# Token mixing as a difference, a second split product, and a new order in the loop of a macaron block kernel

## The chip, the cores and the metric

The kernel runs on one core of a Trainium2 chip. Its time is the device time of one execution in microseconds (us). The kernel before takes 679.93 us, the median of three runs (679.33 to 680.65).

## The reference

The input `x` is 8 sequences of 1024 tokens with 256 channels, all float32. Three sublayers follow one another, each on the layer norm of its input: a half-weighted RWKV channel-mix FFN (FFN 1), a causal linear attention with its own layer norm behind it, and the same FFN again (FFN 2):

```python
def ffn(x, W_r, W_k, W_v, mu_r, mu_k):
    x_prev = concatenate([zeros(B, 1, C), x[:, :-1, :]], axis=1)
    xr = mu_r * x + (1.0 - mu_r) * x_prev
    xk = mu_k * x + (1.0 - mu_k) * x_prev
    r = sigmoid(xr @ W_r.T)
    k_act = square(relu(xk @ W_k.T))
    return r * (k_act @ W_v.T)

x = x + 0.5 * ffn(layernorm(x), ...)
x = x + attention(layernorm(x), ...)     # elu(q)+1, elu(k)+1, cumulative k v^T, output product, layer norm
x = x + 0.5 * ffn(layernorm(x), ...)
```

## The kernel before

**Tiling.** One step is 128 tokens of two sequences at once (a pair, `p` in the code): 4 pairs of sequences by 8 tiles of tokens give 32 steps (k = 0 to 31). The FFN's mixed operands and K lie with the channels on the partitions, in two halves (`ci`) of 128 channels, so that a tile is 128 x 512 float32: two halves by two sequences by 128 tokens.

**Stages of a step in an FFN.** ACT normalises x into `h` (`normalise`). TensorE transposes it into one PSUM bank, `bank_T` (`ffn_T`), which FFN 1, the attention and FFN 2 share. `previous_part` on ACT then makes `f.w`: for xk and for xr, the transposed tile times (1 - mu), written one token to the right, with a carried column ahead of it. `mix` on DVE adds mu times the tile that still lies in `bank_T`. TensorE multiplies: K (`ffn_K`, from xk, into `bank_K`), R (`ffn_R`, from xr, into `bank_R`) and V (`ffn_V`, into `bank_V`). ACT makes relu and square of K (`k_relu`, `k_square`) and the tanh of R (`r_tanh`), DVE multiplies the gate (`gate`), and POOL adds the residual (`x1_sum`, `x3_sum`). `bank_T` is free for the next transposes when both mixes are through (`mixed_f1`, `mixed_f2`).

**Split products.** A float32 product of 128 x 256 shows in the trace as two MATMUL rows; R of one step is 8 rows. Where `split_steps` allows, an operand is kept as a float32r high part (`high_part`, ACT) and a float32r low part (`low_part`, POOL), and the product is three products of parts (`split_products`, line 421), 12 rows for a step. Before, that holds for R of FFN 1 in steps 7 to 31 and V of FFN 1 in steps 7 to 30. All else goes through `products`, line 414.

**Order.** Every engine has a program of its own, written out by hand: `fill`, a `body` in a hardware loop over iterations 8 to 31 (24 passes), and `drain`. `stage(work, lag, ...)` in the body does `work` for step i - lag. Engines meet through semaphores that count steps. In `ffn_K(k, q, f, left, d)` and the like, `left(k + d)` waits until the contents that were in the PSUM bank have been read. The engines' bodies of one number don't run at one time: DVE's pass is about one TensorE pass behind, which is why the same step has another lag there. SP's queue (loads, stores, and the placing of v) has its own loop, and no change touches it.

The TensorE body runs: transposes of the attention's output, V of FFN 1, output product, T of FFN 1, K of FFN 2, transpose of k, R of FFN 2, K of FFN 1, T of attention, V of FFN 2, kv, q, states' growth, attention chunks, scores, T of FFN 2, R of FFN 1.

Of the kernel before, what the change touches and what calls it, by code (L numbers as in the profile page):

```python
# [15 lines left out]
def macaron_program(nc, x, Wq, bq, Wk, bk, Wv, bv, Wc, We, Wo, bo, gamma, beta, W_r, W_k, W_v, mu_r, mu_k, out):  # L16
# [31 lines left out]
    with ctx:  # L48
# [27 lines left out]
        omur, omuk = sb("omur", P, CI), sb("omuk", P, CI)  # L76
# [14 lines left out]
        def ffn_buffers(n):  # L91
# [5 lines left out]
            f.w = sb(f"{n}_w", P, 2, CI, 2, P + 1)  # L97
            f.carry = sb(f"{n}_carry", P, NT + 1, 2 * CI * 2)
# [5 lines left out]
                   ("stats", "mv", "veps", "rstd", "nmr", "h", "hTp", "w", "carry", "xk", "xr",  # L104
# [12 lines left out]
        f2.split = {}  # L117
        f2.split_steps = {}
# [72 lines left out]
        mu_ready = sem("mu_ready")  # L191
# [162 lines left out]
        def _(pe):  # L354
# [89 lines left out]
            def mixed_f1(k):  # L444
                evacuated(f1.s["xk"], k)
                evacuated(f1.s["xr"], k)

            def mixed_f2(k):
                evacuated(f2.s["xk"], k)
                evacuated(f2.s["xr"], k)  # L450
# [226 lines left out]
            def fill():  # L677
# [98 lines left out]
                k_transpose(5, 1, A_out, -1)  # L776
# [7 lines left out]
                ffn_R(2, 0, f2, q_out, 3)  # L784
                ffn_K(7, 1, f1, relu_f2, -5)
# [11 lines left out]
            def body(stage):  # L797
# [75 lines left out]
        def _(act):  # L873
# [112 lines left out]
            def fill():  # L986
                normalise_x(0, 0)
                previous_part(0, 0, f1, psT1)
# [4 lines left out]
                previous_part(1, 1, f1, psT1)  # L993
# [6 lines left out]
                previous_part(2, 0, f1, psT1)  # L1000
# [5 lines left out]
                previous_part(3, 1, f1, psT1)  # L1006
# [14 lines left out]
                previous_part(4, 0, f1, psT1)  # L1021
# [14 lines left out]
                previous_part(0, 0, f2, psT2)  # L1036
# [3 lines left out]
                previous_part(5, 1, f1, psT1)  # L1040
# [12 lines left out]
                previous_part(1, 1, f2, psT2)  # L1053
# [3 lines left out]
                previous_part(6, 0, f1, psT1)  # L1057
# [13 lines left out]
                previous_part(2, 0, f2, psT2)  # L1071
# [3 lines left out]
                previous_part(7, 1, f1, psT1)  # L1075
# [4 lines left out]
                high_part(7, 1, f1, "xr", "rp")  # L1080
                evacuate_h2T(6, 0)

            def body(stage):
                stage(r_tanh, 6, f2)
                stage(k_relu, 1, f1)
                stage(k_square, 1, f1)
                stage(block_diagonal_k, 3)
                stage(high_part, 1, f1, "ka", "vp")
                stage(normalise_x2, 5)
                stage(exp_k, 2)  # L1090
                stage(mask_v, 2)
                stage(previous_part, 5, f2, psT2)
                stage(evacuate_output, 4)
                stage(r_tanh, 1, f1)
                stage(normalise_x, 0)
                stage(exp_q, 2)
                stage(previous_part, 0, f1, psT1)
# [4 lines left out]
                stage(high_part, 0, f1, "xr", "rp")  # L1102

            def drain():
                k_relu(31, 1, f1)
                r_tanh(26, 0, f2)
# [4 lines left out]
                previous_part(27, 1, f2, psT2)  # L1111
# [12 lines left out]
                previous_part(28, 0, f2, psT2)  # L1124
# [9 lines left out]
                previous_part(29, 1, f2, psT2)  # L1134
# [5 lines left out]
                previous_part(30, 0, f2, psT2)  # L1140
# [4 lines left out]
                previous_part(31, 1, f2, psT2)  # L1145
# [8 lines left out]
        def _(dve):  # L1154
            v = nc.vector

            def mixing_factors():

                dve.wait_ge(mu_loaded, MU_ALL)
                v.tensor_scalar(omuk[:], muk[:], -1.0, 1.0, ALU.mult, ALU.add)  # L1160
                v.tensor_scalar(omur[:], mur[:], -1.0, 1.0, ALU.mult, ALU.add).then_inc(mu_ready, 1)
# [212 lines left out]
            def fill():  # L1374
                x_statistics(0, 0)
                x_statistics(1, 1)
                mix(0, 0, f1, psT1, "xr", 1, mur, "rp")
# [6 lines left out]
                x_statistics(3, 1)  # L1384
                mix(1, 1, f1, psT1, "xk", 0, muk, "kp")
# [6 lines left out]
                x_statistics(4, 0)  # L1392
                mix(2, 0, f1, psT1, "xr", 1, mur, "rp")
# [6 lines left out]
                k_feature(0, 0)  # L1400
                mix(3, 1, f1, psT1, "xk", 0, muk, "kp")
# [13 lines left out]
                x1_statistics(3, 1)  # L1415
                mix(4, 0, f1, psT1, "xk", 0, muk, "kp")
# [15 lines left out]
                k_bias(3, 1)  # L1432
                mix(0, 0, f2, psT2, "xr", 1, mur, "rp")
# [6 lines left out]
                q_bias(3, 1)  # L1440
                mix(5, 1, f1, psT1, "xr", 1, mur, "rp")
# [10 lines left out]
                mask_state(3, 1)  # L1452
                mix(1, 1, f2, psT2, "xk", 0, muk, "kp")
# [7 lines left out]
                x1_statistics(5, 1)  # L1461
                mix(6, 0, f1, psT1, "xk", 0, muk, "kp")
# [12 lines left out]
                k_feature(5, 1)  # L1475
# [3 lines left out]
            def body(stage):  # L1479
                stage(mix, 6, f2, psT2, "xk", 0, muk, "kp")  # L1480
                stage(mix, 6, f2, psT2, "xr", 1, mur, "rp")
# [4 lines left out]
                stage(mix, 1, f1, psT1, "xr", 1, mur, "rp")  # L1486
                stage(y_statistics, 5)
# [344 lines left out]
```

## Time and profile before

| | |
|---|---|
| median of three runs | 679.93 us |
| the profiled execution | 677.85 us |
| its span | 676.1 us |
| PE busy | 657.7 us (97%) |
| DVE busy | 513.1 us (76%) |
| ACT busy | 465.2 us (69%) |
| POOL busy | 428.3 us (63%) |
| DMA | mean 35 GB/s |

The span goes from the first to the last instruction that was profiled; the execution's own time is 1.75 us longer. PE is TensorE's matmul side, PEld its weight loads, which overlap with it. A line such as L414 is a line of the code above, and many stages share one.

### The profile page before, as it was taken

The page shows a single profiled execution, that of the slowest core. Times are in us where ns is not written, and L with a number is a line of the kernel's source. Part 1 is how long each engine was busy: PE and PEld are TensorE (multiplying, and loading weights), DVE is VectorE, ACT ScalarE, POOL GpSimd, SP SyncE. Part 2 cuts the span into 40 slices and gives each one's busy share as a digit, 9 for nine tenths or more (in the row PEclk, how much of TensorE's full clock was granted, in tenths as well). Part 3 has the DMA queues.
Part 4 walks back from the last instruction along what each step waited for, and adds up shares of the span by engine and source line. Part 5 has one row for each costly group of instructions (what it writes and reads, how often), then busy time and mean ns, then how long its engine had stood idle before and what let it go on. Part 6 is the DMA issues. An engine that isn't in the chain of part 4 may idle for free.

```text
span 676.1 us, 29289 instructions
## 1 busy us (share of the span) xinstructions
PE 657.7 (97%) x11335; PEld 584.2 (86%) x11335; DVE 513.1 (76%) x1458; ACT 465.2 (69%) x1172; POOL 428.3 (63%) x755
## 2 busy tenths in 40 slices
PE   8799999999899999999999999999999999999997
PEld 7688788888899899999989999998999999988775
DVE  4657757887788888788888878888787888867773
ACT  4566666686677787777778777777777777765523
POOL 4834545675767676776767667766766776665331
PEclk9989999999999999999999999999999999999999
DMA  6110100111110111111011111101111111000201
GB/s 178 59 18 9 12 10 20 32 37 39 41 25 21 37 37 38 39 39 37 10 36 37 37 39 39 39 11 33 37 37 39 39 39 24 21 22 21 59 2 47
DMA packets 64681, 23.56 MB, mean 35 GB/s; under 512 B 46592, under 2 KB 64640, under 8 KB 64640
## 3 DMA queue, kind: packets, MB, share of 16 engines
q1 hardware_dynamic: 63936, 22.83, 13.9%
q8 instruction: 28, 0.46, 0.3%
q10 hardware_dynamic: 704, 0.16, 0.1%
q14 instruction: 13, 0.11, 0.1%
HBM read 12.36 MB, written 10.62 MB: 34 GB/s over the span
## 4 chain that ended last, share of the span: by engine, by line
PE 93%; issue 2%; DVE 2%; POOL 1%; ACT 1%; DMA 1%; SPq 0%; DVEq 0%; POOLq 0%; ACTq 0%
PE bank_K L414 16%; PE bank_R L414 10%; PE bank_V L414 9%; PE bank_R L589 9%; PE bank_B L414 8%; PE bank_T L501 7%; PE bank_R L421 5%; PE bank_B L628 5%; PE bank_V L421 5%; PE bank_A L622 5%; PE bank_A L414 4%; PE bank_B L657 4%; PE bank_K L606 2%; PE bank_B L501 2%; DMA wr_raw<-in_L_ffn_W_r_dram 1%
## 5 line engine op out<-in xcount | busy, mean ns | idle before, releaser
L414 PE MATMUL bank_K<-f_xk,wkT 128*128 128x256 f32 x512 | 122.8, 383 | 2.3 <-DVE f_xk L1251 2.3
L913 ACT ACTIVATE f_w<-bank_T,omuk 128x256 f32<-128x256 f32 x128 | 53.7, 471 | 88.3 <-PE bank_T L501 88.3
L414 PEld LDWEIGHTS bank_K<-f_xk,wkT 128*128 128x128 f32 x512 | 95.3, 192 | 15.8 <-issue 3.1
L414 PE MATMUL bank_V<-wvT,f_ka 128*128 128x256 f32 x316 | 75.3, 380 | 0.3 <-issue 0.3
L414 PE MATMUL bank_R<-wrT,f_xr 128*128 128x256 f32 x312 | 74.2, 381 | 0.7 <-DVE f_xr L1251 0.7
L1251 DVE SCALAR_TENSOR_TENSOR f_xk<-bank_T,muk,f_w 128x256 f32<-128x256 f32 x128 | 55.9, 478 | 18.9 <-ACT f_w L913 17.5
L1673 POOL TENSOR_TENSOR x<-x_in,f_t 128x512 f32<-128x512 f32 x32 | 40.7, 1272 | 40.7 <-DVE f_t L1261 40.7
L414 PEld LDWEIGHTS bank_R<-wrT,f_xr 128*128 128x128 f32 x312 | 56.8, 190 | 9.5 <-DVE f_xr L1251 0.9
L414 PEld LDWEIGHTS bank_V<-wvT,f_ka 128*128 128x128 f32 x316 | 57.3, 190 | 7.4 <-issue 0.9
L589 PE MATMUL bank_R<-h2T,wkvq 128*32 128x128 f32 x2048 | 62.5, 274 | 0.0
L414 PE MATMUL bank_B<-wo_p,attnT 128*128 128x256 f32 x256 | 60.9, 380 | 1.1 <-ACT attnT L978 1.0
L589 PEld LDWEIGHTS bank_R<-h2T,wkvq 128*32 128x32 f32 x2048 | 54.1, 110 | 4.4 <-issue 1.2
L1251 DVE SCALAR_TENSOR_TENSOR f_xr<-bank_T,mur,f_w 128x256 f32<-128x256 f32 x128 | 55.4, 474 | 1.0 <-ACT f_w L913 1.0
L1666 POOL TENSOR_TENSOR f_xr_s<-f_xr,f_xr_s 128x512 fp32r<-128x512 f32 x25 | 32.0, 1282 | 35.8 <-ACT f_xr_s L935 35.8
L913 ACT ACTIVATE f_w<-bank_T,omur 128x256 f32<-128x256 f32 x128 | 53.8, 480 | 0.0
L1261 DVE SCALAR_TENSOR_TENSOR f_t<-f_th,bank_V 128x512 f32<-128x512 f32 x63 | 43.0, 683 | 14.1 <-issue 6.2
L414 PEld LDWEIGHTS bank_B<-wo_p,attnT 128*128 128x128 f32 x256 | 46.3, 190 | 7.3 <-ACT attnT L978 1.9
L939 ACT ACTIVATE f_relu<-bank_K 128x512 f32<-128x512 f32 x64 | 37.8, 591 | 21.3 <-PE bank_K L414 21.3
L1679 POOL TENSOR_TENSOR x<-x,f_t 128x512 f32<-128x512 f32 x31 | 39.9, 1286 | 18.6 <-DVE f_t L1261 18.6
L1687 POOL TENSOR_TENSOR h2b<-h,bo_rep 128x512 f32<-128x512 f32 x32 | 40.7, 1272 | 12.3 <-DVE y L1346 10.7
L1709 POOL TENSOR_TENSOR st<-sp,st 128x204 f32<-128x204 f32 x32 | 20.0, 625 | 43.9 <-DVE sp L1318 43.5
L1632 POOL TENSOR_TENSOR f_rstd<-f_veps,neg_half 128x2 f32<-128x2 f32 x64 | 44.4, 694 | 5.0
(145 smaller groups left out, 1630.4 us busy)
## 6 DMA issues: line engine op xcount, KB each, us to landing
x_in<-in_L_attn_x_dram SPq DMA_DIRECT2D x32, 256.0 KB, 2.8
out_dram<-x SPq DMA_DIRECT2D x31, 256.0 KB, 2.1
v_scratch<-vaug SPq DMA_DIRECT2D x64, 34.0 KB
vbd<-v_scratch SPq DMA_DIRECT2D x128, 16.0 KB, 2.2
wk_raw<-in_L_ffn_W_k_dram SPq DMA_DIRECT2D x1, 256.0 KB, 3.6
wr_raw<-in_L_ffn_W_r_dram SPq DMA_DIRECT2D x1, 256.0 KB, 4.2
wv_raw<-in_L_ffn_W_v_dram SPq DMA_DIRECT2D x1, 256.0 KB, 4.6
wq_raw<-in_L_attn_Wq_dram SPq DMA_DIRECT2D x1, 256.0 KB, 3.0
```

What stands on the lines that cost most here:

```text
L414: last = mm(out_of, lhs_of(ci), rhs_of(ci), start=ci == 0, stop=ci == CI - 1)
L421: last = mm(out_of, lhs_of(hl, ci), rhs_of(hr, ci), start=n == 0, stop=n == len(terms) - 1)
L501: last = tr(ps[:, ci, p, :], src[:, p, ci * P:(ci + 1) * P], ident[:])
L589: last = mm(psQ[o:o + C, g, :], wkvq[:, ci, w:w + C], h2T[:, ci, p, :], start=ci == 0, stop=ci == CI - 1, skip_group_check=True, tile_posi ...
L913: last = activation(f.w[:, i, ci, :, 1:], ps[:, ci], ACT.Identity, scale=omu[:, ci:ci + 1])
L939: activation(f.relu[:].rearrange("q c p t -> q (c p t)"), bank_K[:, :], ACT.Relu).then_inc(f.s["relu"], 1)
L1251: last = v.scalar_tensor_tensor(out=f.mixed[name][:, q, ci], in0=ps[:, ci], scalar=mu[:, ci:ci + 1], in1=f.w[:, i, ci, :, 0:P], op0=ALU.mu ...
L1261: v.scalar_tensor_tensor(out=f.t1[:], in0=f.th[:], scalar=1.0, in1=psV, op0=ALU.add, op1=ALU.mult).then_inc(f.s["t1"], 1)
L1632: g_.tensor_tensor(rstd[:], veps[:], neg_half[:], ALU.pow).then_inc(s[names[1]], 1)
L1673: g_.tensor_tensor(x1[:, q], x_in[:, k % NT], f1.t1[:], ALU.add).then_inc(f1.s["y"], 1)
L1679: g_.tensor_tensor(x3[:, q], x2[:, q], f2.t1[:], ALU.add).then_inc(f2.s["y"], 1)
L1687: g_.tensor_tensor(h2b[:, q], h2[:], bo_rep[:].unsqueeze(1).broadcast_to([P, 2, D]), ALU.add).then_inc(A["h2b"], 1)
```

## The change

The mixed operands are written another way. With h for the token and hp for the one before it, mu h + (1 - mu) hp is hp + mu (h - hp). ACT's `previous_token` now makes a single shifted copy `f.hs` of the transposed tile; DVE's new `difference` subtracts it from the tile in `bank_T` into `f.d`; and `mix` computes both operands from `f.d` and `f.hs`, which both lie in SBUF. `mixed_f1` and `mixed_f2` wait for `f.d` alone. The factors 1 - mu and their semaphore go.

```diff
-            def previous_part(k, q, f, ps):
+            def previous_token(k, q, f, ps):
                 n = k % NT
...
-                elif f is f1:
-                    act.wait_ge(mu_ready, 1)
-                columns = f.w[:].rearrange("q i c p t -> q (i c p) t")
+                columns = f.hs[:].rearrange("q c p t -> q (c p) t")
                 activation(columns[:, :, 0], f.carry[:, n], ACT.Copy)
                 act.wait_ge(f.s["hTp"], upto(k))
-                for i, omu in enumerate((omuk, omur)):
-                    for ci in range(CI):
-                        last = activation(f.w[:, i, ci, :, 1:], ps[:, ci], ACT.Identity, scale=omu[:, ci:ci + 1])
-                last.then_inc(f.s["w"], 1)
+                activation(f.hs[:, :, :, 1:], ps, ACT.Copy).then_inc(f.s["w"], 1)
                 act.wait_ge(f.s["w"], upto(k))
                 activation(f.carry[:, n + 1], columns[:, :, P], ACT.Copy).then_inc(f.s["carry"], 1)
...
+            def difference(k, q, f, ps):
+                dve.wait_ge(f.s["w"], upto(k))
+                v.tensor_tensor(f.d[:], ps, f.hs[:, :, :, 0:P], ALU.subtract).then_inc(f.s["d"], 1)
+
             def mix(k, q, f, ps, name, i, mu, product):
-                dve.wait_ge(f.s["w"], upto(k))
+                dve.wait_ge(f.s["d"], upto(k))
                 if has(k - 2):
                     dve.wait_ge(f.s[product], upto(k - 2))
                 for ci in range(CI):
-                    last = v.scalar_tensor_tensor(out=f.mixed[name][:, q, ci], in0=ps[:, ci], scalar=mu[:, ci:ci + 1],
-                                                  in1=f.w[:, i, ci, :, 0:P], op0=ALU.mult, op1=ALU.add)
+                    last = v.scalar_tensor_tensor(out=f.mixed[name][:, q, ci], in0=f.d[:, ci], scalar=mu[:, ci:ci + 1],
+                                                  in1=f.hs[:, ci, :, 0:P], op0=ALU.mult, op1=ALU.add)
```

R of FFN 2 becomes a split product in steps 3 to 26, which are the 24 passes of the loop:

```diff
-        f2.split = {}
-        f2.split_steps = {}
+        f2.split = {"xr": sb_split("f2_xr_s", CI, 2, P)}
+        f2.split_steps = {"xr": (3, 26)}
```

The four bodies are put in another order:

```diff
 # TensorE
                 stage(ffn_K, 5, f2, S_out, 2)
+                stage(ffn_R, 5, f2, tanh_f1, 4)
                 stage(k_transpose, 2, A_out, -1)
-                stage(ffn_R, 5, f2, tanh_f1, 4)
+                stage(ffn_V, 5, f2, gate_f1, 4)
+                stage(attn_T, 1, mixed_f1, 1)
                 stage(ffn_K, 0, f1, relu_f2, -5)
-                stage(attn_T, 1, mixed_f1, 1)
-                stage(ffn_V, 5, f2, gate_f1, 4)
 # ACT, the whole body after
+                stage(r_tanh, 6, f2)
+                stage(k_relu, 1, f1)
+                stage(block_diagonal_k, 3)
+                stage(high_part, 1, f1, "xr", "rp")
+                stage(k_square, 1, f1)
+                stage(high_part, 1, f1, "ka", "vp")
+                stage(exp_k, 2)
+                stage(normalise_x2, 5)
+                stage(previous_token, 5, f2, psT2)
+                stage(r_tanh, 1, f1)
+                stage(evacuate_output, 4)
+                stage(high_part, 5, f2, "xr", "rp")
+                stage(normalise_x, 0)
+                stage(previous_token, 0, f1, psT1)
+                stage(exp_q, 2)
+                stage(k_relu, 5, f2)
+                stage(k_square, 5, f2)
+                stage(normalise_x1, 1)
+                stage(mask_v, 2)
+                stage(evacuate_h2T, 1)
 # DVE, the whole body after
+                stage(difference, 6, f2, psT2)
+                stage(mix, 6, f2, psT2, "xr", 1, mur, "rp")
+                stage(mix, 6, f2, psT2, "xk", 0, muk, "kp")
+                stage(gate, 2, f1)
+                stage(x_statistics, 0)
+                stage(attention_residual, 5)
+                stage(x1_statistics, 2)
+                stage(difference, 1, f1, psT1)
+                stage(k_feature, 3)
+                stage(y_statistics, 5)
+                stage(mix, 1, f1, psT1, "xk", 0, muk, "kp")
+                stage(centre_y, 5)
+                stage(x2_sum, 5)
+                stage(x2_statistics, 5)
+                stage(mix, 1, f1, psT1, "xr", 1, mur, "rp")
+                stage(q_feature, 3)
+                stage(k_bias, 2)
+                stage(gate, 6, f2)
+                stage(v_bias, 2)
+                stage(q_bias, 2)
+                stage(mask_state, 3)
+                stage(normalise_output, 4)
+                stage(causal_mask, 3)
 # POOL, the whole body after
+                stage(y_factors, 5)
+                stage(x1_and_beta, 3)
+                stage(x2_factors, 5)
+                stage(low_part, 1, f1, "xr")
+                stage(low_part, 1, f1, "ka")
+                stage(x3_sum, 6)
+                stage(states, 3)
+                stage(x_factors, 0)
+                stage(low_part, 5, f2, "xr")
+                stage(x1_sum, 1)
+                stage(h2_and_bo, 2)
+                stage(x1_factors, 1)
```

In `fill` and `drain` a `difference` stands ahead of the first mix of each step (9 in DVE's fill, 7 in its drain); the transpose of k for step 5 comes later in TensorE's fill, and k's feature map and one high part move from the last lines of the fill or body into the passes and the drain. Nothing else changes there.

## Rows read from the trace of the kernel before

**Rows 1.** Page: busy us (share of span) xinstructions.

```profile
PE 657.7 (97%) x11335; PEld 584.2 (86%) x11335; DVE 513.1 (76%) x1458; ACT 465.2 (69%) x1172; POOL 428.3 (63%) x755
```

**Rows 2.** Stretches: us, busy us (x) by engine, PEclk, DMA share.

```profile
184.75:596.54 411.79, 411.79 (x7415) 373.68 (x7413) 336.13 (x945) 307.84 (x778) 289.97 (x484) 1.00 0.14 33
```

**Rows 3.** TensorE in order: start us, us, engine line op.

```profile
300.66 1.89 PE L414 MATMUL bank_K<-f_xk,wkT 128*128 128x256 f32 x8
...
302.50 1.89 PE L414 MATMUL bank_R<-wrT,f_xr 128*128 128x256 f32 x8
...
304.23 1.89 PE L414 MATMUL bank_K<-f_xk,wkT 128*128 128x256 f32 x8
...
306.39 1.89 PE L414 MATMUL bank_V<-wvT,f_ka 128*128 128x256 f32 x8
```

**Rows 4.** Chain of waits, one pass: start us, us, what.

```profile
302.66 1.73 PE bank_R L414 x8
...
314.98 1.43 PE bank_R L421 x12
```

**Rows 5.** Groups: names xcount | busy, mean ns | idle before.

```profile
L913 ACT ACTIVATE f_w<-bank_T,omuk 128x256 f32<-128x256 f32 x128 | 53.7, 471 | 88.3 <-PE bank_T L501 88.3
...
L935 ACT ACTIVATE f_xr_s<-f_xr 128x512 fp32r<-128x512 f32 x25 | 15.6, 623 | 0.0
...
L1251 DVE SCALAR_TENSOR_TENSOR f_xk<-bank_T,muk,f_w 128x256 f32<-128x256 f32 x128 | 55.9, 478 | 18.9 <-ACT f_w L913 17.5
...
L1339 DVE TENSOR_TENSOR attn<-bank_B,rden 128x512 f32<-128x512 f32 x32 | 22.1, 691 | 1.1
...
L1358 DVE SCALAR_TENSOR_TENSOR z<-y,y_mv,gamma_rep 128x256 f32<-128x256 f32 x64 | 28.6, 486 | 0.9
...
L1333 DVE TENSOR_SCALAR den<-bank_B 128x32 f32<-128x32 f32 x32 | 6.1, 192 | 31.2 <-PE bank_B L657 31.1
...
L1666 POOL TENSOR_TENSOR f_ka_s<-f_ka,f_ka_s 128x512 fp32r<-128x512 f32 x24 | 30.7, 1277 | 0.0
```

**Rows 6.** DVE beside POOL: start us, us, what.

```profile
125.85 1.90 DVE L1370 SCALAR_TENSOR_TENSOR x<-z,y_rstd,x1b 128x256 f32<-128x256 f32 x2 [0.67 <-POOL y_rstd L1632]
...
125.99 1.48 POOL L1666 TENSOR_TENSOR f_xr_s<-f_xr,f_xr_s 128x512 fp32r<-128x512 f32 x1 [0.27 <-ACT f_xr_s L935]
...
307.79 1.27 POOL L1666 TENSOR_TENSOR f_xr_s<-f_xr,f_xr_s 128x512 fp32r<-128x512 f32 x1 [1.61 <-ACT f_xr_s L935]
...
308.16 1.45 DVE L1311 SCALAR_TENSOR_TENSOR qf<-yq,eq 128x512 f32<-128x512 f32 x1
```

**Rows 7.** Query feature map L1311: min/median/max ns.

```profile
L1311 DVE SCALAR_TENSOR_TENSOR qf<-yq,eq x32: 658/1016/1450, 35.4 to 633.8; 128x512 f32<-128x512 f32 x32
```

**Rows 8.** Fill, in order: start us, us, what.

```profile
20.41 1.97 PE L414 MATMUL bank_K<-f_xk,wkT 128*128 128x256 f32 x8 [0.72 <-DVE f_xk L1251]
...
73.09 1.99 PE L414 MATMUL bank_B<-wo_p,attnT 128*128 128x256 f32 x8 [0.95 <-ACT attnT L978]
```

**Rows 9.** Drain, in order: start us, us, what.

```profile
645.56 1.99 PE L414 MATMUL bank_R<-wrT,f_xr 128*128 128x256 f32 x8 [0.68 <-DVE f_xr L1251]
...
657.17 1.27 POOL L1679 TENSOR_TENSOR x<-x,f_t 128x512 f32<-128x512 f32 x1 [6.68 <-DVE f_t L1261]
...
666.55 0.87 DVE L1251 SCALAR_TENSOR_TENSOR f_xk<-bank_T,muk,f_w 128x256 f32<-128x256 f32 x2 [4.95 <-ACT f_w L913]
...
667.57 1.96 PE L414 MATMUL bank_K<-f_xk,wkT 128*128 128x256 f32 x8 [0.93 <-DVE f_xk L1251]
...
667.94 0.87 DVE L1251 SCALAR_TENSOR_TENSOR f_xr<-bank_T,mur,f_w 128x256 f32<-128x256 f32 x2
...
669.37 1.89 PE L414 MATMUL bank_R<-wrT,f_xr 128*128 128x256 f32 x8
...
669.57 0.60 ACT L939 ACTIVATE f_relu<-bank_K 128x512 f32<-128x512 f32 x1 [2.81 <-PE bank_K L414]
...
670.20 0.63 ACT L945 ACTIVATE f_ka<-f_relu 128x512 f32<-128x512 f32 x1
```

More of the change, by code:

```diff
@@ L987, in fill @@
                 normalise_x(0, 0)
-                previous_part(0, 0, f1, psT1)
+                previous_token(0, 0, f1, psT1)
                 normalise_x(1, 1)
@@ L992, in fill @@
                 k_square(0, 0, f1)
-                previous_part(1, 1, f1, psT1)
+                previous_token(1, 1, f1, psT1)
                 normalise_x(2, 0)
@@ L999, in fill @@
                 evacuate_h2T(0, 0)
-                previous_part(2, 0, f1, psT1)
+                previous_token(2, 0, f1, psT1)
                 normalise_x(3, 1)
@@ L1005, in fill @@
                 exp_q(0, 0)
-                previous_part(3, 1, f1, psT1)
+                previous_token(3, 1, f1, psT1)
                 k_relu(2, 0, f1)
@@ L1020, in fill @@
                 evacuate_h2T(2, 0)
-                previous_part(4, 0, f1, psT1)
+                previous_token(4, 0, f1, psT1)
                 evacuate_output(0, 0)
@@ L1035, in fill @@
                 normalise_x2(0, 0)
-                previous_part(0, 0, f2, psT2)
+                previous_token(0, 0, f2, psT2)
                 evacuate_output(1, 1)
@@ L1039, in fill @@
                 normalise_x(6, 0)
-                previous_part(5, 1, f1, psT1)
+                previous_token(5, 1, f1, psT1)
                 normalise_x1(4, 0)
@@ L1052, in fill @@
                 exp_q(4, 0)
-                previous_part(1, 1, f2, psT2)
+                previous_token(1, 1, f2, psT2)
                 evacuate_output(2, 0)
@@ L1056, in fill @@
                 block_diagonal_k(3, 1)
-                previous_part(6, 0, f1, psT1)
+                previous_token(6, 0, f1, psT1)
                 k_relu(1, 1, f2)
@@ L1070, in fill @@
                 exp_k(5, 1)
-                previous_part(2, 0, f2, psT2)
+                previous_token(2, 0, f2, psT2)
                 evacuate_output(3, 1)
@@ L1074, in fill @@
                 mask_v(5, 1)
-                previous_part(7, 1, f1, psT1)
+                previous_token(7, 1, f1, psT1)
                 k_relu(2, 0, f2)
@@ L1110, in drain @@
                 normalise_x2(27, 1)
[L1111 removed]
+                previous_token(27, 1, f2, psT2)
                 r_tanh(31, 1, f1)
@@ L1123, in drain @@
                 normalise_x2(28, 0)
-                previous_part(28, 0, f2, psT2)
+                previous_token(28, 0, f2, psT2)
                 exp_k(31, 1)
@@ L1376, in fill @@
                 x_statistics(1, 1)
+                difference(0, 0, f1, psT1)
                 mix(0, 0, f1, psT1, "xr", 1, mur, "rp")
@@ L1384, in fill @@
                 x_statistics(3, 1)
+                difference(1, 1, f1, psT1)
                 mix(1, 1, f1, psT1, "xk", 0, muk, "kp")
@@ L1392, in fill @@
                 x_statistics(4, 0)
+                difference(2, 0, f1, psT1)
                 mix(2, 0, f1, psT1, "xr", 1, mur, "rp")
@@ L1400, in fill @@
                 k_feature(0, 0)
+                difference(3, 1, f1, psT1)
                 mix(3, 1, f1, psT1, "xk", 0, muk, "kp")
@@ L1415, in fill @@
                 x1_statistics(3, 1)
+                difference(4, 0, f1, psT1)
                 mix(4, 0, f1, psT1, "xk", 0, muk, "kp")
@@ L1432, in fill @@
                 k_bias(3, 1)
+                difference(0, 0, f2, psT2)
                 mix(0, 0, f2, psT2, "xr", 1, mur, "rp")
@@ L1440, in fill @@
                 q_bias(3, 1)
+                difference(5, 1, f1, psT1)
                 mix(5, 1, f1, psT1, "xr", 1, mur, "rp")
@@ L1452, in fill @@
                 mask_state(3, 1)
+                difference(1, 1, f2, psT2)
                 mix(1, 1, f2, psT2, "xk", 0, muk, "kp")
@@ L1461, in fill @@
                 x1_statistics(5, 1)
+                difference(6, 0, f1, psT1)
                 mix(6, 0, f1, psT1, "xk", 0, muk, "kp")
@@ L1507, in drain @@
                 x1_statistics(30, 0)
+                k_feature(29, 1)
+                difference(31, 1, f1, psT1)
                 mix(31, 1, f1, psT1, "xk", 0, muk, "kp")
@@ L1520, in drain @@
                 mask_state(29, 1)
+                difference(27, 1, f2, psT2)
                 mix(27, 1, f2, psT2, "xk", 0, muk, "kp")
@@ L1540, in drain @@
                 centre_y(29, 1)
+                difference(28, 0, f2, psT2)
                 mix(28, 0, f2, psT2, "xk", 0, muk, "kp")
@@ L1554, in drain @@
                 y_statistics(30, 0)
+                difference(29, 1, f2, psT2)
                 mix(29, 1, f2, psT2, "xr", 1, mur, "rp")
@@ L1563, in drain @@
                 gate(29, 1, f2)
+                difference(30, 0, f2, psT2)
                 mix(30, 0, f2, psT2, "xr", 1, mur, "rp")
@@ L1568, in drain @@
                 x2_statistics(31, 1)
+                difference(31, 1, f2, psT2)
                 mix(31, 1, f2, psT2, "xk", 0, muk, "kp")
```

49 lines of the change are left out of this document (12 added, 37 removed).

## The prediction

> **What bounds the kernel now.** I read the page's busy times first: TensorE is busy 657.7 of 676.1 us, the others 63 to 76% [rows 1]. That share alone could hide a stall, so next comes the busy time by stretch. From 184.75 to 596.54 us the loop makes 21 passes, and TensorE's busy time is the whole 411.79 us, at full clock: 19.61 us a pass, with no gap [rows 2]. In the same stretch DVE is busy 336.13/21 = 16.0 us a pass, ACT 14.7, POOL 13.8. The chain of waits inside a pass stays on TensorE from end to end (pieces of it in [rows 4]). So in the loop only two things change the time: TensorE instructions that get shorter, and a wait that becomes long enough to open a gap. Work taken off ACT is worth nothing there by itself. The 18.4 us in which TensorE is idle lie almost all in fill and drain.
>
> **The loop: what R of FFN 2 saves.** An unsplit R takes 304.23 - 302.50 = 1.73 us [rows 3], and 1.73 us in the chain, against 1.43 us for the split R of FFN 1 in the same pass [rows 4]. The 12 rows of a split product are thus cheaper than the 8 of a float32 one by 0.30 us. The same matrices and shapes are used, so 24 passes give 24 x 0.30 = 7.2 us. The new period would be 19.31 us.
>
> **The loop: does anything open a gap?** I lay the new bodies along TensorE's pass, with 0 at the transposes of the attention's output and the durations of the rows. TensorE: T of FFN 1 at 3.59, K of FFN 2 at 4.0, its R at 5.75, transpose of k at 7.18, V of FFN 2 at 7.3, T of attention at 9.0, K of FFN 1 at 9.5, kv at 11.2, states' growth at 13.9, T of FFN 2 at 17.4, R of FFN 1 at 17.8.
>
> ACT loses, for each step and FFN, four passes over 128 x 256 of 471 to 480 ns, and gets one over 128 x 512, for which I take 0.6 us, since the high part, of that shape, has 623 ns; it also gets such a high part of xr [rows 5]. In sum -3.8 + 1.2 + 0.6 = -2.0 us a pass. It is covered.
>
> DVE gets two subtractions over 128 x 512 with one operand in PSUM. The nearest row of that shape is the scaling of the attention's output, 691 ns [rows 5]; with the wait for its own result I take 0.75 us, so +1.5 us a pass. The mixes now read two SBUF operands; the row of that kind, z, has 486 ns against 478 ns for the mix before [rows 5], so nothing in itself. Below zero it can't be: the count is the same. DVE had 19.6 - 16.0 = 3.6 us free, of which about 1.0 us was the wait for the attention's denominators (31.2 us ahead of 32 instructions [rows 5], in nearly every step). It keeps about 1.8 us under the new period.
>
> POOL gets the low part of xr, 1277 ns [rows 5], and goes to 15.1 us a pass. In its order this stands ahead of x1's sum, and behind that are h2's sum, the factors of x1, ACT's normalisation and T of attention: I get xr mixed at 1.2, high part till 1.9, low part till 3.2, x1 till 4.5, factors till 7.1, normalised at 8.2, wanted at 9.0. R of FFN 2 wants the low part only at 5.75. T of FFN 1 has its operand at 2.9 against 3.6. SP's queue is moved past nothing.
>
> The tight spot is V of FFN 2. Before, it began 306.39 - 302.39 = 4.0 us after the end of K of FFN 2 (K's start is at 300.66 and it takes 1.73 us) [rows 3]. Now only R (1.43) and one transpose (0.11) lie between: 1.54 us. In the drain, relu begins 0.20 us after K's last instruction (669.57 against R's start at 669.37) and the square ends at 670.83, 1.46 us after K [rows 9]. From the end of an operand to the product took 0.15 us (there the mix of xk ends at 667.42, K begins at 667.57), so V is late by 1.46 + 0.15 - 1.54 = 0.07 us if nothing is prefetched, and by nothing if the handover is hidden under the transpose. I take 0.04 us, 24 x 0.04 = +1.0 us; bounds 0 and 1.7. Queued behind V are all later products of the pass, so a gap here isn't made good.
>
> **The shared cost: DVE and POOL.** The trace shows that they block each other. The x2 pair, which reads z and x1b from SBUF, takes 1.90 us at 125.85 where a pair of z, two instructions of 486 ns that overlap a little, stays under 1.0: POOL's low part began at 125.99, and the second instruction got through only when that ended at 127.47 [rows 6]. The query feature map takes 658 ns undisturbed and 1450 ns at most [rows 7]; at 308.16 it is 1.45 us long behind a low part from 307.79 to 309.06 [rows 6]. The mixes before had one operand in PSUM and never took over 487 ns. The rows thus say that a mix now waits for the whole of a large POOL operation that is under way, up to 1.27 us.
>
> The Trainium skill, SBUF — State Buffer, section Who interferes with whom, states this as a rule: a DVE instruction with two SBUF inputs contends with a GpSimd instruction that reads SBUF, and whoever is first holds the shared ports for the whole instruction. By that rule, the trace agrees, at 1.90 us and 1450 ns. It speaks against this change.
>
> In my layout of the pass the four mix pairs fall at 0.4 to 2.0 (POOL in its small factors, then waiting for the high part), at 7.4 (small factors of y) and at 12.3 (small factors of x2). Only the pair z, at 8.2, meets a large operation, x1's beta sum. So one block of 1.27 us, within the 1.8 us. Price in the loop: 0.
>
> **Fill.** K of step 1 waits for DVE's mix, 20.41 us [rows 8], with ACT's part long ready: the subtraction adds 0.75. At 73.09 the output product has waited 0.95 us for ACT's copy of its operand [rows 8], which stood behind the four passes of previous_part: one copy instead of them gives back about 1.0. Blocks on the way, some 0.5. Sum +0.3, bounds -1.0 and +1.5.
>
> **Drain.** DVE stands on the path. R of step 29 waits for its mix (0.68 at 645.56 [rows 9]) behind the residual's statistics: +0.75. K of step 30 waits behind the subtraction of step 30: +0.75. The mix of step 30 would then begin while POOL adds x3, 657.17 to 658.44 [rows 9]: +0.7. The last T, copy, subtraction and mix are 0.2 shorter than four passes and a mix. The last xr mix, at 667.94, meets POOL's next x3 sum, so R of step 31 and V behind it come 0.8 later. Sum +2.8, bounds 0 and +4.
>
> **The sum.** -7.2 + 1.0 + 0.3 + 2.8 = -3.1 us on the profiled execution, 677.85 us, thus 674.75. The median of the runs shown lies 2.08 us above it, and I carry the difference over: 679.93 - 3.1 = 676.8 us.
>
> **Rivals.** (A) DVE becomes the bound, through the port, in the loop. Without blocks DVE has 16.0 + 1.5 - 0.5 (the block already in the feature map, half of the 0.8 at its worst and of 0.35 at its median, rounded) = 17.0 us of work, and about 0.1 us of waits for its own results that can't be filled. One block: 18.4, hidden. The second decides: 17.1 + 2.54 = 19.64 us, above 19.31, so the passes would be as long as before and the time 679.93 + 24 x 0.03 + 3.1 = 683.8. A third costs 1.27 us a pass more, over 710 us. For it speaks that POOL has seven operations of 1.27 us in a pass of 19.3, so that a mix placed by chance would meet one nearly half the time; against it, that my layout finds the mixes in POOL's quiet parts, and that the blocked engine slides behind the other and then stays in step with it.
>
> (B) V of FFN 2 comes later than I have it: ACT's exponential of q, 0.5 us, stands right before the relu, with 0.25 us to spare. If T of FFN 1 or its copy slips so that the relu starts 0.3 us late, V is 0.34 late in each pass and the saving is gone: 679.93 + 24 x 0.04 + 3.1 = 684.0.
>
> (C) All of it is hidden: no gap ahead of V, and in the drain the shorter ACT part pays for the subtraction. Then -7.2 us and no more, 672.7. For it speaks that previous rows show ACT's part ahead of half of DVE's waits; against it, that at 645 and 658 us it had long ended.
>
> (D) R in two FFNs being split saves nothing, since the rows' ends are modelled. Against it speaks that the starts give the same 1.73; the time would be 679.93 + 4.1 = 684.0.
>
> **Chances.** Forecast 0.50, with its own range 674.5 to 679; A 0.20, B 0.11, C 0.16, D 0.03. Within 0.2% is 678.6 to 681.3, about what the measurement can't tell from no change. Faster: 0.44 of the forecast, all of C, 0.04 of A and B (gaps half as large), 0.64. Same: 0.06 and 0.07 of A and B, 0.13. Slower: 0.23. Leaving out the worst of A (three blocks) and the best of C with a gain in the fill, the range is 672.3 to 684.2.
>
> **What would show it.** Right: passes of 19.3 to 19.4 us; 24 more float32r R groups of 1.43 us; bank_R by line 414 gone from the loop; DVE busy 18 us or more a pass; the mean of a mix over 500 ns. Wrong in the saving: a split R of FFN 2 over 1.6 us. Wrong in the gap: TensorE idle ahead of V of FFN 2 for over 0.1 us, ended by ACT's square. Wrong by A: TensorE waits for mixes or for the denominators' chain, mixes of 1.0 us and more in two places of a pass, DVE without idle time. Wrong in the drain: R of step 31 right behind K, or the stretch behind the last pass no longer than before. The forecast falls if passes last over 19.5 us or under 19.25, or if the stretches outside the loop change by less than 0 or more than 5 us together.

## The result and the profile after

The changed kernel takes 746.2 us (743.34 to 747.58, four runs) where the kernel before takes 679.63: the ratio is 1.0983, with an interval of 1.0944 to 1.1022. The forecast was 676.8 us, with a range up to 684.2. The time rose by 66.6 us where a fall of 3.1 was forecast: wrong in sign, and off by 69 us.

The page of the changed kernel, busy times, and two of its groups (line engine op, names, shapes, count | busy us, mean ns | idle before it, releaser):

```profile
PE 665.7 (90%) x11431; PEld 584.6 (79%) x11431; DVE 540.9 (73%) x1520; ACT 421.6 (57%) x1004; POOL 482.4 (65%) x779
...
L1701 POOL TENSOR_TENSOR h2b<-h,bo_rep 128x512 f32<-128x512 f32 x32 | 40.6, 1270 | 76.6 <-DVE y L1342 75.0
...
L1204 DVE BATCH_NORM_STATS2 f_stats<-x_in 128x6 f32 (+1 forms) x64 | 24.0, 417 | 71.1 <-DMA x_in<-in_L_attn_x_dram 70.8
```

TensorE's busy time is 8 us more than in [rows 1], but the span is 67 us longer. The last row is the one to find: DVE sat idle for 71 us ahead of the statistics of x, and what ended that was a DMA, the load of x. In the kernel before that wait is 3.9 us in all, the first load of the program.

The stretch from the first to the last transpose of k in steps 8 to 29, 21 passes (us, then busy us by engine, granted clock, DMA share), answers to [rows 2]:

```profile
193.57:658.88 465.31, 418.70 (x7500) 374.88 (x7498) 346.92 (x984) 283.73 (x673) 336.44 (x506) 0.99 0.12 29
```

A pass is 465.31/21 = 22.16 us, against 19.61. TensorE is busy 90% of it, DVE, ACT and POOL less: nobody is the bound. Of the 67.4 us by which the span grew, 53.5 are in these 21 passes, 7.9 from the first transpose of k to step 8 (some of that in the loop's first passes), 5.1 behind step 29, and 0.9 ahead of the first transpose of k.

The chain of waits through one such pass (start us, us, what) shows a ring:

```profile
380.73 1.11 PE bank_B L625 x64
381.86 2.27 DMA v_scratch<-vaug
384.15 0.58 SPq L322
...
386.07 0.61 SPq L322
...
388.38 2.80 DMA x_in<-in_L_attn_x_dram
...
391.71 0.41 DVE f_stats L1204
...
393.17 1.26 POOL h2b L1701
...
396.69 0.59 ACT h L881
...
397.33 0.66 PE bank_T L498 x4
397.99 1.73 PE bank_K L413 x8
...
402.95 1.11 PE bank_B L625 x64
```

TensorE ends the attention chunks, and only then may the second half of v be written to its scratch tensor (`place_v` waits for `Dp`, the semaphore that counts the chunks); SP waits 2.27 us for it to land, issues four placements of 0.6 us, the store and the load of x, which lands after 2.80 us. DVE's statistics of x stand ahead of y and of x1's statistics, so these wait too, and with them POOL's h2 and the factors, ACT's normalisation, T of attention, K, kv, q, and the next chunks, at 402.95: 22.2 us after the last ones. A loop that is bound by such a ring has no busy engine; the view of waits finds it, the busy shares don't.

Why did it not close before? These rows are of the kernel before, in its pass from 302 to 322 us; the first is DVE's statistics of x, the second SP's load for the next step:

```profile
309.73 0.73 DVE L1213 BATCH_NORM_STATS2 f_stats<-x_in 128x6 f32 x2
```

```profile
319.17 0.40 SPq L265 DMA_DIRECT2D x_in<-in_L_attn_x_dram  x1
```

The load at 319.17 lands at about 322 (2.8 us is its median, from issue to landing), and its statistics come one pass after 309.73, at 329.3: 7.3 us of slack. The new order puts `x_statistics` behind `gate` of FFN 1 instead of behind `v_bias`, some 10 us earlier in the pass. That is 2.7 us more than the slack, and DVE waits 70.8/25 = 2.8 us a time.

### The profile page after: what moved, and what is told of

Read it like the earlier page. It is cut to its first block, busy times and chain, and to the rows that moved or that the text cites. A ratio compares the mean times of both kernels' runs of the same rounds, so it can differ in the third digit from the quotient of the medians.

```text
span 743.5 us, 29423 instructions
## 1 busy us (share of the span) xinstructions
PE 665.7 (90%) x11431; PEld 584.6 (79%) x11431; DVE 540.9 (73%) x1520; ACT 421.6 (57%) x1004; POOL 482.4 (65%) x779
## 4 chain that ended last, share of the span: by engine, by line
PE 36%; DMA 17%; SPq 12%; DVE 11%; POOL 11%; issue 9%; ACT 3%; DVEq 1%; POOLq 0%; ACTq 0%
DMA x_in<-in_L_attn_x_dram 9%; SPq L322 8%; PE bank_K L413 8%; DMA v_scratch<-vaug 7%; PE bank_R L586 6%; PE bank_B L625 4%; POOL h2b L1701 3%; PE bank_A L413 3%; PE bank_T L498 3%; PE bank_V L413 3%; PE bank_R L413 3%; DVE y L1342 2%; ACT h L881 2%; SPq L299 2%; DVE f_stats L1204 2%
## 5 line engine op out<-in xcount | busy, mean ns | idle before, releaser
L906 ACT ACTIVATE f_hs<-bank_T 128x512 f32<-128x512 f32 x64 | 38.2, 596 | 94.6 <-PE bank_T L498 94.6
L1680 POOL TENSOR_TENSOR f_xr_s<-f_xr,f_xr_s 128x512 fp32r<-128x512 f32 x49 | 62.9, 1284 | 39.2 <-ACT f_xr_s L927 36.6
L881 ACT ACTIVATE h<-x,a_nmr,a_rstd 128x256 f32<-128x256 f32 x64 | 34.9, 593 | 90.2 <-POOL a_nmr L1655 82.4
L420 PE MATMUL bank_R<-wr_s,f_xr_s 128*128 128x256 f32 x588 | 84.4, 293 | 0.0
L420 PEld LDWEIGHTS bank_R<-wr_s,f_xr_s 128*128 128x128 f32 x588 | 75.0, 190 | 1.2
L1204 DVE BATCH_NORM_STATS2 f_stats<-x_in 128x6 f32 (+1 forms) x64 | 24.0, 417 | 71.1 <-DMA x_in<-in_L_attn_x_dram 70.8
L931 ACT ACTIVATE f_relu<-bank_K 128x512 f32<-128x512 f32 x64 | 38.2, 596 | 53.6 <-PE bank_K L413 53.5
L1247 DVE SCALAR_TENSOR_TENSOR f_xr<-f_d,mur,f_hs 128x256 f32<-128x256 f32 x128 | 65.1, 549 | 2.3
L1710 POOL TENSOR_TENSOR x1b<-x,beta_rep 128x512 f32<-128x512 f32 x32 | 41.0, 1280 | 28.0 <-DVE x L1366 28.0
L1247 DVE SCALAR_TENSOR_TENSOR f_xk<-f_d,muk,f_hs 128x256 f32<-128x256 f32 x128 | 55.5, 475 | 0.3
L1687 POOL TENSOR_TENSOR x<-x_in,f_t 128x512 f32<-128x512 f32 x32 | 41.0, 1281 | 19.3 <-DVE f_t L1257 19.3
L944 ACT ACTIVATE f_th<-bank_R 128x512 f32<-128x512 f32 x64 | 38.1, 595 | 23.7 <-PE bank_R L420 12.4
```

Of the source, the lines that this page charges most:

```text
L420: last = mm(out_of, lhs_of(hl, ci), rhs_of(hr, ci), start=n == 0, stop=n == len(terms) - 1)
L881: last = activation(dst[:, p, :], src[:, p, :], ACT.Identity, bias=nmr[:, p:p + 1], scale=rstd[:, p:p + 1])
L1680: g_.tensor_tensor(f.split[name][:, 1], f.full[name][:, q], f.split[name][:, 0].bitcast(F32), ALU.subtract).then_inc(f.low[name], 1)
L1687: g_.tensor_tensor(x1[:, q], x_in[:, k % NT], f1.t1[:], ALU.add).then_inc(f1.s["y"], 1)
L1710: g_.tensor_tensor(x1b[:, q], x1[:, q], beta_rep[:].unsqueeze(1).broadcast_to([P, 2, D]), ALU.add).then_inc(A["x1b"], 1)
```

## Experiments: the late load

Each ratio below is to the kernel before as it ran beside that kernel (medians of 677.86 to 678.23 us).

**The statistics moved back** in the changed kernel:

```diff
                 stage(gate, 2, f1)
-                stage(x_statistics, 0)
                 stage(attention_residual, 5)
...
                 stage(v_bias, 2)
+                stage(x_statistics, 0)
```

> The changed kernel with one line moved: in DVE's body x_statistics stands behind v_bias, late in the pass, as in the kernel before, instead of behind FFN 1's gate. Theory L (late loads): in the changed kernel DVE waits 70.8 us in 25 waits, 2.8 us each, for the load of x, because SP's queue issues the load of a step behind the placing of v, and that waits for TensorE's attention chunks of the same pass; the pass is then 22.1 us long. With the statistics 10 us later in the pass the load has landed: passes of 19.3 to 19.4 us, and a time of 676 to 681 us. Rival P (the port shared by DVE and POOL, my rival A): the passes stay over 21 us and the time over 730, since every mix still reads two operands in SBUF. Rival V (V of FFN 2 close behind K): passes of 19.6 to 20 us, 684 to 690 us.

Measured: 679.16 us, ratio 1.0026 (0.9997 to 1.0056). The 21 passes:

```profile
189.56:596.58 407.02, 407.02 (x7499) 373.07 (x7498) 346.30 (x986) 283.77 (x673) 332.04 (x504) 1.00 0.14 33
```

407.02/21 = 19.38 us, with TensorE busy throughout. One line moved takes back 67 us by the medians, 65 by the two ratios. P, as an explanation of the result, and V fall.

**The load one step earlier**, the changed kernel's order kept:

```diff
-            LOAD, PLACE, STORE = 0, 2, 7
+            LOAD, PLACE, STORE = -1, 2, 7
...
-            with sp_eng.Fori(AFTER // 2, STEPS // 2) as m:
+            with sp_eng.Fori(AFTER // 2, STEPS // 2 - 1) as m:
...
-            for i in range(STEPS, STEPS + STORE):
+            for i in range(STEPS - 2, STEPS + STORE):
```

> The changed kernel with its DVE order kept, but SP loads x one step ahead of now (LOAD = -1: the load of step i + 1 is issued in pass i). Theory L: the load has landed when the early statistics ask for it, so the wait of 2.8 us goes although the order stays; passes of 19.3 to 19.4 us, 676 to 681 us, as with the statistics moved back. A rival O (the early statistics are harmful in themselves, since they push y, x1's statistics and all behind them 0.9 us back in DVE's order): 690 us or more. Rival P: over 730.

Measured: 680.89 us, ratio 1.0049 (1.0025 to 1.0073), passes of 406.84/21 = 19.37 us. The early statistics aren't harmful in themselves (O falls); it is the load that was late.

**The same line moved up in the kernel before**, and nothing else:

```diff
                 stage(gate, 2, f1)
+                stage(x_statistics, 0)
...
                 stage(v_bias, 2)
-                stage(x_statistics, 0)
```

> The kernel before with that one line moved up in DVE's body, behind FFN 1's gate; nothing else of the change. Theory L: this alone is enough. The same ring of waits closes (chunks, placing of v, load, statistics, x1's statistics, T of attention, kv, q, chunks), passes of 21.5 to 22.5 us, 725 to 750 us. If the change's other parts are needed to make it long (rival M: DVE's longer work, or V moved up), it stays under 700 us.

Measured: 722.88 us, ratio 1.0672 (1.0640 to 1.0704), just short of the 725 expected; passes of 454.56/21 = 21.65 us. Its view of waits (engine, line, releaser: us in total, times, longest) has the same row:

```profile
DVE f_stats L1213 <- DMA x_in<-in_L_attn_x_dram: 69.8, 25, 4.0
```

So the move is enough by itself to close the ring; the changed kernel's is 0.5 us a pass longer, which no run took apart.

## Experiments: what the other parts cost

**The difference alone** in the old order, R of FFN 2 unsplit: `previous_token`, `difference` and `mix` as in the change, `difference` ahead of the first mix of each step.

```diff
+                stage(difference, 6, f2, psT2)
                 stage(mix, 6, f2, psT2, "xk", 0, muk, "kp")
                 stage(mix, 6, f2, psT2, "xr", 1, mur, "rp")
...
+                stage(difference, 1, f1, psT1)
                 stage(mix, 1, f1, psT1, "xk", 0, muk, "kp")
```

> The kernel before with the mixing as a difference alone (one shifted copy on ACT, difference on DVE ahead of the first mix of each step, mixes from SBUF), in the old order and with R of FFN 2 unsplit. If DVE's extra 1.5 us a pass is hidden and the port costs nothing in the loop: passes of 19.6 us and 680 to 683 us, the increase in the drain. If the port is a cost (rival P), a mix in the loop is over 1 us long in some place of each pass and passes last 20 us or more: 690 us or more.

Measured: 706.91 us, ratio 1.0438 (1.0412 to 1.0464); passes of 432.76/21 = 20.61 us. In order of time, DVE and then POOL:

```profile
409.18 1.91 DVE L1250 SCALAR_TENSOR_TENSOR f_xk<-f_d,muk,f_hs 128x256 f32<-128x256 f32 x2
...
414.14 0.75 DVE L1207 BATCH_NORM_STATS2 a_stats<-x 128x6 f32<-128x256 f32 x2 [1.06 <-POOL x L1690]
...
415.79 0.88 DVE L1250 SCALAR_TENSOR_TENSOR f_xk<-f_d,muk,f_hs 128x256 f32<-128x256 f32 x2
```

```profile
408.08 1.29 POOL L1696 TENSOR_TENSOR x<-x,f_t 128x512 f32<-128x512 f32 x1
409.33 1.48 POOL L1713 TENSOR_TENSOR x1b<-x,beta_rep 128x512 f32<-128x512 f32 x1
412.76 1.28 POOL L1690 TENSOR_TENSOR x<-x_in,f_t 128x512 f32<-128x512 f32 x1 [1.96 <-DVE f_t L1260]
```

The pair at 409.18 takes 1.91 us and that at 415.79 takes 0.88. At 409.18 POOL is adding x3 until 409.37; the first instruction gets through, POOL's next large operation runs until 410.81, and only behind that, at 411.09, does the second end. One xk pair of each pass in the loop is as long (1.91 to 2.00 us). The cost is handed on: the gate, x1's sum at 412.76, and DVE's own statistics, which waited 1.06 us for it.

**The mixes read from PSUM**, with DVE's instructions and their number as in that kernel. This one leaves the mixing incomplete (it computes mu h + hp) and serves for the time alone:

```diff
-                    last = v.scalar_tensor_tensor(out=f.mixed[name][:, q, ci], in0=f.d[:, ci], scalar=mu[:, ci:ci + 1],
+                    last = v.scalar_tensor_tensor(out=f.mixed[name][:, q, ci], in0=ps[:, ci], scalar=mu[:, ci:ci + 1],
...
-                evacuated(f1.s["d"], k)
+                evacuated(f1.s["xk"], k)
+                evacuated(f1.s["xr"], k)
```

(and so for `mixed_f2`)

> The difference alone in the old order, with the difference still made, but the mixes reading the tile in PSUM instead of it (mu h + hp: the mixing is left incomplete, so that the output differs), and bank_T held until both mixes are through, as before the change. DVE does the same instructions, 1.5 us a pass more than before; only the second SBUF operand of the mixes goes. Rival A's mechanism (the port shared with POOL sets the pass of 20.65 us): no mix over 0.5 us, passes of 19.6 to 19.8, 681 to 685 us. If DVE's longer work is the cause: passes of 20.3 us and more, 697 us or more.

Measured: 683.52 us, ratio 1.0080 (1.0056 to 1.0104); passes of 411.93/21 = 19.62 us.

**Its control**, the mixes from SBUF and `bank_T` held as long:

```diff
-                evacuated(f1.s["d"], k)
+                evacuated(f1.s["xk"], k)
+                evacuated(f1.s["xr"], k)
```

(and so for `mixed_f2`)

> The control of the one before: difference alone in the old order, mixes from the difference in SBUF, and bank_T held until both mixes are through. Port theory: mixes of 1.5 us in every second pass at least, passes of 20.6 us or longer, 706 us or more. If it was the early release of bank_T that made it slow, passes fall to 19.6 us.

Measured: 709.02 us, ratio 1.0450 (1.0423 to 1.0476); passes of 432.97/21 = 20.62 us. The two kernels differ in one operand of the mixes. The groups of both (first the mixes from PSUM, then those from SBUF):

```profile
L1252 DVE SCALAR_TENSOR_TENSOR f_xk<-bank_T,muk,f_hs 128x256 f32<-128x256 f32 x128 | 56.0, 479 | 3.2
L1252 DVE SCALAR_TENSOR_TENSOR f_xr<-bank_T,mur,f_hs 128x256 f32<-128x256 f32 x128 | 55.5, 475 | 0.3
```

```profile
L1252 DVE SCALAR_TENSOR_TENSOR f_xk<-f_d,muk,f_hs 128x256 f32<-128x256 f32 x128 | 80.1, 666 | 3.2
L1252 DVE SCALAR_TENSOR_TENSOR f_xr<-f_d,mur,f_hs 128x256 f32<-128x256 f32 x128 | 61.6, 521 | 0.2
```

The mean of an xk mix goes from 479 to 666 ns, and the pass gets 1.0 us longer. So the mechanism of rival A is real: the second SBUF operand makes the mixes wait for POOL, and here it costs 25 us. In the changed kernel's loop it isn't there: no mix in it is over 0.65 us, and with the load repaired TensorE waits for none. The 1.5 us of subtractions alone are hidden (19.62 against 19.61).

**R of FFN 2 split, alone**, in the old order:

```diff
-        f2.split = {}
-        f2.split_steps = {}
+        f2.split = {"xr": sb_split("f2_xr_s", CI, 2, P)}
+        f2.split_steps = {"xr": (3, 26)}
 # ACT
                 stage(r_tanh, 1, f1)
+                stage(high_part, 5, f2, "xr", "rp")
                 stage(normalise_x, 0)
 # DVE
+                stage(mix, 6, f2, psT2, "xr", 1, mur, "rp")
                 stage(mix, 6, f2, psT2, "xk", 0, muk, "kp")
-                stage(mix, 6, f2, psT2, "xr", 1, mur, "rp")
 # POOL
                 stage(x_factors, 0)
+                stage(low_part, 5, f2, "xr")
                 stage(low_part, 1, f1, "ka")
```

> The kernel before with R of FFN 2 as a split product in the loop, alone: the old mixing and order, except that the xr mix of FFN 2 goes ahead of the xk mix, high_part stands behind FFN 1's tanh on ACT and low_part behind x_factors on POOL. Each pass replaces 1.73 us by 1.43 on TensorE and V of FFN 2 keeps its 4 us behind K. If the saving stands alone and what the rest of the change costs lies in fill and drain: passes of 19.3 us, fill and drain as before, 670 to 672 us where the kernel before has 678 (-7 us, ratio 0.989 to 0.991). Rival: the saving needs the new order, since in the old one POOL's low part comes too late for x1's sum and T of attention; then passes of 19.4 to 20 us and no gain.

Measured: 828.36 us, ratio 1.2211 (1.2180 to 1.2241), far outside both; the miss is mine, in the placing. POOL and TensorE in order of time:

```profile
399.66 1.27 POOL L1667 TENSOR_TENSOR f_xr_s<-f_xr,f_xr_s 128x512 fp32r<-128x512 f32 x1 [6.25 <-ACT f_xr_s L935]
400.89 1.26 POOL L1667 TENSOR_TENSOR f_ka_s<-f_ka,f_ka_s 128x512 fp32r<-128x512 f32 x1
```

```profile
402.28 2.92 PE L421 MATMUL bank_V<-wv_s,f_ka_s 128*128 128x256 f32 x12 [4.33 <-POOL f_ka_s L1667]
405.00 3.03 PE L414 MATMUL bank_B<-wo_p,attnT 128*128 128x256 f32 x8
```

POOL waited 6.25 us for the new high part with the low part of FFN 1's ka queued behind it, and V of FFN 1, which leads TensorE's next pass, waited 4.33 us for that. From start to start V then takes 405.00 - 402.28 = 2.72 us and the output product 2.87, where in the pass of the kernel before it is 1.51 and 1.73:

```profile
316.60 1.67 PE L421 MATMUL bank_V<-wv_s,f_ka_s 128*128 128x256 f32 x12
318.10 1.89 PE L414 MATMUL bank_B<-wo_p,attnT 128*128 128x256 f32 x8
319.83 0.60 PE L501 MATMUL bank_T<-ident,f_h 128*128 128x128 f32 x4
```

Passes of 545.69/21 = 26.0 us: a second ring of the same kind as the result's, 6.7 us over the 19.3 expected. In the pass shown the wait is 4.3 us of this, and the slow V and output product 2.4: the last section comes back to them.

**The same with one line moved** in POOL's body:

```diff
                 stage(x_factors, 0)
-                stage(low_part, 5, f2, "xr")
...
                 stage(x1_and_beta, 3)
+                stage(low_part, 5, f2, "xr")
                 stage(x1_sum, 1)
```

> The split alone on the kernel before, as in e5, with one line moved: in POOL's body low_part of FFN 2's xr stands behind x1_and_beta instead of behind x_factors. In e5 it was ahead of FFN 1's low parts of the next V: POOL waited 6.3 us a pass for a high part that ACT could make only after TensorE had done the V that waited for POOL. With the low part behind x1_and_beta nothing of its own pass waits for it but x1's sum, 0.7 us later than before. Ring theory: passes of 19.3 us, fill and drain as before, ratio to the kernel before 0.988 to 0.992 (671 to 673 us where it has 678). If the split in the old order has another cost (x1's sum and T of attention late): passes of 19.4 to 19.7 us, ratio 0.993 to 1.003.

Measured: 669.73 us, ratio 0.9879 (0.9857 to 0.9902), at the lower edge of what the ring theory expected. It beats both kernels, by 1.2% and 10%.

```profile
184.12:589.64 405.52, 405.52 (x7498) 371.74 (x7497) 326.58 (x946) 319.55 (x799) 314.67 (x505) 1.00 0.14 34
```

405.52/21 = 19.31 us, the saving of 0.30 us a pass to the hundredth, with fill and drain as before. The time fell by 8.1 us, 0.9 more than 24 passes explain; the interval (6.6 to 9.7 us) takes in 7.2.

**The last mix first**, in the drain of the changed kernel with the statistics moved back:

```diff
                 mix(31, 1, f2, psT2, "xk", 0, muk, "kp")
-                gate(30, 0, f2)
                 mix(31, 1, f2, psT2, "xr", 1, mur, "rp")
+                gate(30, 0, f2)
```

> The changed kernel with the statistics moved back (as in the first experiment), and in DVE's drain the last xr mix ahead of the gate of step 30, so that POOL's x3 sum can't hold the port under it. If the second instruction of that mix was blocked (1.89 us for the pair instead of 0.87): the pair takes under 1.0 us, the last R starts 0.8 to 1.7 us earlier behind the last K, and the time is about 1 us below that of the first experiment. If the blocked mix isn't on the path: no change.

Measured: 679.43 us, ratio 1.0022 (1.0004 to 1.0040), not to be told from the first experiment's 679.16. The trace tells more. The last xr mix in the first experiment, and then here:

```profile
672.97 1.89 DVE L1247 SCALAR_TENSOR_TENSOR f_xr<-f_d,mur,f_hs 128x256 f32<-128x256 f32 x2
```

```profile
667.72 0.88 DVE L1247 SCALAR_TENSOR_TENSOR f_xr<-f_d,mur,f_hs 128x256 f32<-128x256 f32 x2
```

The pair falls from 1.89 to 0.88 us, and R of step 31 starts 1.80 us behind K instead of 2.40, less than the 0.8 us expected at least. That 0.6 us is on the path of the profiled runs (from the last transposes to the end 8.50 us instead of 9.18), but lies below what the timing resolves.

## Why the prediction failed, point by point

**What bounds the kernel**: right for the kernel before. But "in the loop only two things change the time" was used only on waits that I looked for.

**The split saves 0.30 us**: right. With the load repaired, in the pass of the second experiment, TensorE in order of time (start us, us, what):

```profile
399.18 1.89 PE L413 MATMUL bank_K<-f_xk,wkT 128*128 128x256 f32 x8
400.72 1.77 PE L420 MATMUL bank_R<-wr_s,f_xr_s 128*128 128x256 f32 x12
402.33 0.27 PE L593 MATMUL bank_A<-ident,kf 128*128 128x128 f32 x1
402.44 1.98 PE L413 MATMUL bank_V<-wvT,f_ka 128*128 128x256 f32 x8
404.25 0.60 PE L498 MATMUL bank_T<-ident,h 128*128 128x128 f32 x4
```

K and R of FFN 2 take 402.33 - 399.18 = 3.15 us, against 3.46 for two of 1.73.

**The gap ahead of V of FFN 2**: the place was right, the size small: V takes 404.25 - 402.44 = 1.81 us instead of 1.73. That is 0.08 us in each pass, just above the upper of my two bounds (0.07), where I took 0.04; it is also what parts this pass of 19.37 us from the 19.31 of the split alone. TensorE shows no wait there, so that it is V waiting for the square is argued, not shown.

**"SP's queue is moved past nothing"**: this is the step that failed. SP's own program did stay as it was, but a stage that waits for SP's load was moved ahead of its landing. The layout of the pass follows the moved stages of ACT, POOL and TensorE, and of DVE's the mixes and z. `x_statistics`, which went up over ten stages of DVE's old body, has no time in it, and nothing asks what it waits for itself: a load whose issue stands behind `place_v`'s waits and the store's in SP's queue. So the sum has only the +1.0 us ahead of V for gaps in the loop. The runs show 22.16 - 19.38 = 2.8 us a pass in its place, 67 us in the changed kernel, and 43 to 48 us for the same move in the kernel before. None of my rivals had it.

**Rival A, the port**: what it reads from the rows holds for POOL's large operations. The Trainium skill, SBUF — State Buffer, section Who interferes with whom, has it that a DVE instruction with two SBUF inputs contends with a GpSimd instruction that reads SBUF. By that rule, the pair of kernels that differ in one operand agrees, at 666 against 479 ns. That whoever is first holds the ports for the whole instruction, as the prediction cites, doesn't hold for POOL's small ones. Here z, with both inputs in SBUF, starts inside a `y_rstd` of POOL and isn't held up, and the measurement decides (first experiment, DVE and then POOL):

```profile
248.62 0.87 DVE L1354 SCALAR_TENSOR_TENSOR z<-y,y_mv,gamma_rep 128x256 f32<-128x256 f32 x2
```

```profile
248.44 0.81 POOL L1646 TENSOR_TENSOR y_rstd<-y_veps,neg_half 128x2 f32<-128x2 f32 x1
```

My claim that the new order finds POOL's quiet parts held. The expectation of one block at z didn't: z and x2 have 478 and 481 ns in the changed kernel, at most 515, no block at all. Nor is the old block in the query feature map left: its mean goes from 1106 ns to 697. So in the loop DVE is busy 346.30/21 = 16.5 us a pass, where I had 18 or more as a sign of being right.

**Fill**: mis-sized. I took +0.3 us. From the first transpose of k to step 8 the first experiment takes 143.61 us and the kernel before 141.97, 1.6 us more although two passes in it are shorter by 0.23: about +2.1. Of this, 1.4 us lies between the transposes of k of steps 2 and 4: 37.66 us in the first experiment and 37.69 with the difference alone, against 36.27 in the kernel before and 36.47 with the mixes read from PSUM. So it comes with the mixes' second SBUF operand: two xr pairs there, at 75.80 and 99.00 in the first experiment, take 1.93 and 1.88 us. The rest was not taken apart. Nor is the part ahead of the first transpose of k: that comes at 40.5 to 43.4 us in the four traces with the old fill, and at 42.0 to 47.3 in the seven with the difference in it, so one pair of traces (0.9 us later in the profile after) says little.

**Drain**: +2.8 was forecast. From the transpose of k of step 29 to the end of TensorE's last product the second experiment takes 79.75 us, the kernel before 76.45: +3.3. The blocks came where they were laid: the xr pair of step 30 takes 1.45 us, that of step 31 1.89. The first experiment takes 82.12 us, 2.4 more: 0.9 of it up to K of step 30, which was not taken apart, and 1.5 from there to the last transposes, for which the last section has the cause.

**The sum without the ring**: -5.5 in the loop, +2.1 in the fill (its start left out) and +3.3 to 5.7 in the drain give 0 to +2.3 us, and the first experiment measured +0.26% (-0.2 to +3.8 us). The saving would have been given back outside the loop even with the load in time: the forecast of -3.1 us doesn't stand for that kernel either. Of the other rivals, B and D fall with the passes of 19.38 and 19.31 us, and C with the drain.

## What to carry to other kernels

When an order is worked out anew, list for every moved stage each thing that it waits for, the DMAs first, with the time at which each is there in the trace of before; slack is counted from the landing, and a load's issue stands behind all waits of its queue. Waits of one queue for another's work in the same pass close rings, and their length replaces any busy time as the period: twice here, one line in the wrong place cost many times (67 and 150 us, the second in part by a lower clock) what the split could bring (7 us). A saving on the bounding engine is worth taking alone: the split by itself took 8 us off, while the whole change with its load repaired took nothing off.

## What the hardware showed that I had not expected

TensorE's clock fell in the drain. In the first experiment TensorE ran 16 products of the identity from 658.57, then had nothing for 1.94 us, waiting for the late mix of step 30:

```profile
662.46 2.69 PE L413 MATMUL bank_K<-f_xk,wkT 128*128 128x256 f32 x8 [1.94 <-DVE f_xk L1247]
664.94 2.92 PE L413 MATMUL bank_R<-wrT,f_xr 128*128 128x256 f32 x8
```

```profile
662.40:667.70 5.30, 5.24 (x16) 4.32 (x17) 2.67 (x10) 1.23 (x2) 1.23 (x4) 0.68 0.05 16
```

K and R, of 1.73 us each, took 2.5 and 2.8, at a granted clock of 0.68 of the full 2.4 GHz on average, which is a part of the stretch at the 1.2 GHz level. The second experiment had the same wait ahead of the same product, behind the same 16, and stayed at 1.00:

```profile
661.01 1.99 PE L413 MATMUL bank_K<-f_xk,wkT 128*128 128x256 f32 x8 [1.94 <-DVE f_xk L1247]
662.84 1.89 PE L413 MATMUL bank_R<-wrT,f_xr 128*128 128x256 f32 x8
```

Six of the traces have this wait of 1.94 us. In four of them (the changed kernel, the first experiment, the one with the last mix first, the control of the mixes from PSUM) K and R take 5.24 to 5.25 us together from K's start, in the other two (the second experiment, the difference alone) 3.55. So the same gap costs nothing in one execution and 1.7 us in another. In the kernel before, that gap was 0.63 us and the clock 1.00 from 640 us to the end; with the mixes from PSUM the gap was 1.35 us and the clock stayed at 1.00 too. The split alone in its first placing had a wait of 4.25 to 4.33 us ahead of V in nearly every pass, and V and the output product behind it ran at a granted clock of 0.55:

```profile
402.28:407.87 5.59, 5.59 (x21) 5.01 (x22) 0.69 (x1) 0.00 (x0) 4.69 (x6) 0.55 0.00 1
```

These runs don't tell which waits bring the clock down; they tell that a wait of TensorE can cost more than itself.
